# The last stage of an attention and expert kernel: one chain of roots split in two and woven into the work around it

## The edit

The root chain (variance plus epsilon, root, reciprocal, one Newton step) is done twice, for tiles 0 to 9 and for tiles 10 to 15. VectorE's instructions of the end stage are put into one hand-written order in which the steps of both chains stand between sums, statistics, centrings and one chunk's output. On ScalarE the first root stands ahead of the normalisations, the second between the eighth and the ninth of them. The first chunk that ScalarE normalises is now also the first to be stored. Each centring raises the semaphore `centred` by itself.

```diff
--- before.py
+++ after.py
@@ -58,7 +58,7 @@
 
     CHUNKS = ((8, 10), (0, 4), (4, 8), (12, 16), (10, 12))
     NORM_ACT, NORM_DVE = (1, 2, 0), (3, 4)
-    ACT_TILES = slice(0, 10)
+    ROOT_TILES = (slice(0, 10), slice(10, NT))
     SA, CA, GA, SB, CB, GB = range(MODS)
 
     ctx = ExitStack()
@@ -462,7 +462,7 @@
             for s in (0, 2, 4):
                 load_rows(sp, s)
             out_tiles = out.rearrange("b (t p) n -> p (b t) n", p=P)
-            for count, s in enumerate(NORM_DVE + NORM_ACT):
+            for count, s in enumerate(NORM_ACT[:1] + NORM_DVE + NORM_ACT[1:]):
                 lo, hi = CHUNKS[s]
                 sp.wait_ge(out_made, count + 1)
                 sp.dma_start(out_tiles[:, lo:hi, :], hn[:, lo:hi, :]).then_inc(st_out, 16)
@@ -788,10 +788,15 @@
             for s in (1, 3):
                 load_rows(act, s)
 
-            act.wait_ge(fin_var, 1)
-            nc.scalar.activation(nwt[:, 2, :], nwt[:, 0, :], ACT.Sqrt).then_inc(fin_root, 1)
+            def root_of(k):
+                part = ROOT_TILES[k]
+                act.wait_ge(fin_var, k + 1)
+                nc.scalar.activation(nwt[:, 2, part], nwt[:, 0, part], ACT.Sqrt).then_inc(fin_root, 1)
+            root_of(0)
             act.wait_ge(fin_stats, 1)
             for s in NORM_ACT:
+                if s == NORM_ACT[-1]:
+                    root_of(1)
                 for t in range(*CHUNKS[s]):
                     nc.scalar.activation(hn[:, t, :], hn[:, t, :], ACT.Identity, scale=rstd[:, t:t + 1],
                                          bias=rv[:, SPARE, t:t + 1]).then_inc(fin_norm, 1)
@@ -1595,59 +1600,95 @@
                     y_bases(e + 1)
 
 
+            def summed(s):
+                lo, hi = CHUNKS[s]
+                dve.wait_ge(ld_y[s], 16)
+                v.tensor_tensor(hn[:, lo:hi, :], y_got[:, lo:hi, 0, :], y_got[:, lo:hi, 1, :], op=ALU.add
+                                ).then_inc(fin_sum, 1)
+
+            def counted(s):
+                dve.wait_ge(fin_sum, s + 1)
+                for t in range(*CHUNKS[s]):
+                    last = v.bn_stats(stats[:, t, :], hn[:, t, :])
+                last.then_inc(fin_stat, 1)
+
             def merged(s):
                 dve.wait_ge(fin_stat, s + 1)
                 for t in range(*CHUNKS[s]):
                     last = v.bn_aggr(mv[:, t, :], stats[:, t, :])
                 last.then_inc(fin_main, 1)
 
-            for s, (lo, hi) in enumerate(CHUNKS):
-                dve.wait_ge(ld_y[s], 16)
-                v.tensor_tensor(hn[:, lo:hi, :], y_got[:, lo:hi, 0, :], y_got[:, lo:hi, 1, :], op=ALU.add
-                                ).then_inc(fin_sum, 1)
+            def centred_tile(t, s):
+                dve.wait_ge(fin_main, s + 1)
+                v.scalar_tensor_tensor(hn[:, t, :], hn[:, t, :], mv[:, t, 0:1], ggb[:, t // TPB, :],
+                                       op0=ALU.subtract, op1=ALU.mult).then_inc(centred, 1)
+
+            def variance_of(k, chunks):
+                part = ROOT_TILES[k]
+                dve.wait_ge(fin_main, chunks)
+                v.tensor_scalar(nwt[:, 0, part], mv[:, part, 1], EPS, None, op0=ALU.add).then_inc(fin_var, 1)
+
+            def refined(k, j):
+
+                part = ROOT_TILES[k]
+                var, z, a = nwt[:, 0, part], nwt[:, 1, part], nwt[:, 2, part]
+                if j == 0:
+                    dve.wait_ge(fin_root, k + 1)
+                    ins = v.reciprocal(z, a)
+                else:
+                    dve.wait_ge(fin_chain, 4 * k + j)
+                    if j == 1:
+                        ins = v.tensor_tensor(a, z, z, op=ALU.mult)
+                    elif j == 2:
+                        ins = v.scalar_tensor_tensor(a, a, -0.5, var, op0=ALU.mult, op1=ALU.mult)
+                    else:
+                        ins = v.scalar_tensor_tensor(rstd[:, part], a, 1.5, z, op0=ALU.add, op1=ALU.mult)
+                ins.then_inc(fin_chain, 1)
+
+            for s in range(3):
+                summed(s)
                 if s >= 1:
                     merged(s - 1)
-                dve.wait_ge(fin_sum, s + 1)
-                for t in range(lo, hi):
-                    last = v.bn_stats(stats[:, t, :], hn[:, t, :])
-                last.then_inc(fin_stat, 1)
-
-            def centre(s):
-
-                dve.wait_ge(fin_main, s + 1)
-                for t in range(*CHUNKS[s]):
-                    last = v.scalar_tensor_tensor(hn[:, t, :], hn[:, t, :], mv[:, t, 0:1], ggb[:, t // TPB, :],
-                                                  op0=ALU.subtract, op1=ALU.mult)
-                last.then_inc(centred, 1)
+                counted(s)
+            summed(3)
+            merged(2)
+            counted(3)
+            variance_of(0, 3)
+            summed(4)
+            refined(0, 0)
+            merged(3)
+            refined(0, 1)
+            counted(4)
+            refined(0, 2)
             dve.wait_ge(ggb_made, 2)
+            centred_tile(12, 3)
+            refined(0, 3)
+            merged(4)
+            part = ROOT_TILES[0]
+            dve.wait_ge(fin_chain, 4)
+            v.scalar_tensor_tensor(rv[:, SPARE, part], mv[:, part, 0], -1.0, rstd[:, part],
+                                   op0=ALU.mult, op1=ALU.mult).then_inc(fin_stats, 1)
+            centred_tile(13, 3)
+            variance_of(1, len(CHUNKS))
             dve.wait_ge(xg_made, B)
-            centre(NORM_DVE[0])
-            merged(len(CHUNKS) - 1)
-            dve.wait_ge(fin_main, len(CHUNKS))
-            var, z, a = nwt[:, 0, :], nwt[:, 1, :], nwt[:, 2, :]
-            v.tensor_scalar(var, mv[:, :, 1], EPS, None, op0=ALU.add).then_inc(fin_var, 1)
-            centre(NORM_DVE[1])
-            dve.wait_ge(fin_root, 1)
-            v.reciprocal(z, a).then_inc(fin_chain, 1)
-            dve.wait_ge(fin_chain, 1)
-            v.tensor_tensor(a, z, z, op=ALU.mult).then_inc(fin_chain, 1)
-            dve.wait_ge(fin_chain, 2)
-            v.scalar_tensor_tensor(a, a, -0.5, var, op0=ALU.mult, op1=ALU.mult).then_inc(fin_chain, 1)
-            dve.wait_ge(fin_chain, 3)
-            v.scalar_tensor_tensor(rstd[:, :], a, 1.5, z, op0=ALU.add, op1=ALU.mult).then_inc(fin_chain, 1)
-            dve.wait_ge(fin_chain, 4)
-            v.scalar_tensor_tensor(rv[:, SPARE, ACT_TILES], mv[:, ACT_TILES, 0], -1.0, rstd[:, ACT_TILES],
-                                   op0=ALU.mult, op1=ALU.mult).then_inc(fin_stats, 1)
-            dve.wait_ge(centred, len(NORM_DVE))
+            centred_tile(14, 3)
+            centred_tile(15, 3)
+            refined(1, 0)
+            centred_tile(10, 4)
+            refined(1, 1)
+            centred_tile(11, 4)
+            refined(1, 2)
+            to_output(dve, NORM_ACT[0], (fin_norm, 4), 1)
+            refined(1, 3)
+            dve.wait_ge(fin_chain, 8)
+            dve.wait_ge(centred, 6)
             for s in NORM_DVE:
                 for t in range(*CHUNKS[s]):
                     last = v.scalar_tensor_tensor(hn[:, t, :], hn[:, t, :], rstd[:, t:t + 1], xr[:, t, :],
                                                   op0=ALU.mult, op1=ALU.add)
                 last.then_inc(out_made, 1)
-            normed_ = 0
-            for count, s in enumerate(NORM_ACT):
-                normed_ += CHUNKS[s][1] - CHUNKS[s][0]
-                to_output(dve, s, (fin_norm, normed_), count + 1)
+            to_output(dve, NORM_ACT[1], (fin_norm, 8), 2)
+            to_output(dve, NORM_ACT[2], (fin_norm, 10), 3)
 
 
 # ---- launch: one core; inputs and outputs as the reference has them ----
```

## The program it belongs to

```python
def _layer_norm(x, gamma, beta):
    mu = jnp.mean(x, axis=-1, keepdims=True)
    var = jnp.mean((x - mu) ** 2, axis=-1, keepdims=True)
    return (x - mu) * jax.lax.rsqrt(var + EPS) * gamma + beta
...
out = jnp.zeros_like(x).at[tok.reshape(-1)].add((y * gate[..., None]).reshape(-1, H))
out = out.reshape(B, S, H) + hidden_states
return _layer_norm(out, gamma, beta)
...
x = x + ga * _L0_attn_ref(h, ...)
h = _layernorm(x, axis=-1) * (1 + cb) + sb
x = x + gb * _L0_ffn_ref(h, ...)
```

## Where the time went without the edit

| | us |
|---|---|
| median of 3 runs | 431.92 |
| lowest, highest | 431.39, 432.51 |
| time of the profiled execution | 432.35 |
| its span in the profile | 430.5 |
| DVE busy, share of the span | 336.8, 78% |
| ACT busy, share of the span | 282.7, 66% |

### Profiler output for the unedited kernel

How to read it: one execution, slowest core, us unless ns; L and a number is a source line. 1 busy time by engine, 2 the same in 40 slices (tenths; PEclk the granted TensorE clock), 3 DMA queues, 4 the chain that set the end, 5 groups by cost and what they waited for, 6 DMA issues and landing times.

```text
span 430.5 us, 8125 instructions
## 1 busy us (share of the span) xinstructions
PE 370.5 (86%) x2577; PEld 321.0 (75%) x2577; DVE 336.8 (78%) x1310; ACT 282.7 (66%) x852; POOL 200.8 (47%) x219
## 2 busy tenths in 40 slices
PE   8988999999999999999999999998856577999200
PEld 2766799999998998999899899888755444887100
DVE  4878988899899899999999989977677783352167
ACT  3577888888888888897898798886410222655103
POOL 4052534953762673574466345355230027776500
PEclk9989999999999999999999999999959858999855
DMA  9898000000000000000000000000099104450063
GB/s 180 227 364 172 1 2 1 2 1 2 1 2 2 1 2 2 1 2 1 2 1 2 2 1 2 0 2 2 8 285 295 3 8 48 48 30 25 0 195 98
DMA packets 35274, 21.74 MB, mean 51 GB/s; under 512 B 16632, under 2 KB 32392, under 8 KB 35104
## 3 DMA queue, kind: packets, MB, share of 16 engines
q1 hardware_dynamic: 31680, 18.19, 16.0%
q0 software_dynamic: 1280, 1.67, 3.8%
q10 hardware_dynamic: 2272, 1.38, 1.1%
HBM read 16.64 MB, written 5.57 MB: 52 GB/s over the span
## 4 chain that ended last, share of the span: by engine, by line
PE 63%; DVE 16%; ACT 7%; DMA 6%; issue 3%; POOL 2%; POOLq 0%; SPq 0%; ACTq 0%; DVEq 0%
PE banks L865 15%; PE banks L867 14%; PE banks L866 14%; PE banks L906 8%; PE banks L1104 4%; ACT S L669 3%; DVE kT L1296 2%; PE banks L1038 2%; DMA wqk<-in_L_attn_Wq_dram 2%; DMA y_got<-ye_dram 1%; DVE S L1291 1%; ACT pT L682 1%; DVE pT L1296 1%; DMA mod<-mod_dram 1%; PE banks L806 1%
## 5 line engine op out<-in xcount | busy, mean ns | idle before, releaser
L554 POOL TENSOR_TENSOR S<-S,rowinv 128x512 f32<-128x512 f32 x64 | 94.0, 1469 | 125.6 <-DVE rowinv L1318 125.6
L669 ACT ACTIVATE S<-S,rowmin 128x128 f32<-128x128 f32 (+1 forms) x256 | 113.5, 447 | 36.6 <-DVE rowmin L1291 36.6
L1291 DVE CUSTOM_DVE_ANT_0 S<-banks,bias_sb 128x128 f32<-128x128 f32 (+1 forms) x256 | 75.9, 353 | 12.6 <-PE banks L867 12.6
L1296 DVE TENSOR_TENSOR pT<-banks,pT 128x512 fp32r<-128x512 f32 x96 | 65.6, 684 | 5.8 <-ACT pT L682 5.5
L906 PE MATMUL banks<-ident,S 128*128 128x128 f32 x384 | 57.7, 272 | 3.1 <-DVE pT L1296 3.1
L682 ACT ACTIVATE pT<-banks 128x512 fp32r<-128x512 f32 x96 | 56.2, 585 | 1.4 <-PE banks L906 1.4
L669 ACT ACTIVATION_READ_ACCUMULATOR S<-S,rowmin 128x1 f32 x256 | 48.9, 191 | 0.0
L906 PEld LDWEIGHTS banks<-ident,S 128*128 128x128 f32 x384 | 44.1, 140 | 4.2 <-DVE pT L1296 3.8
L1296 DVE TENSOR_TENSOR u_r<-banks,u_r 128x512 fp32r<-128x512 f32 x64 | 43.5, 679 | 3.2 <-ACT u_r L694 3.0
L1296 DVE TENSOR_TENSOR kT<-banks,kT 128x512 fp32r<-128x512 f32 x64 | 42.6, 685 | 2.3 <-ACT kT L712 1.2
L865 PE MATMUL banks<-kT,hTq 128*128 128x512 f32 x96 | 41.1, 428 | 3.5 <-DVE rowmin L1291 3.3
(11 more groups left out here) (278 smaller groups left out, 880.1 us busy)
## 6 DMA issues: line engine op xcount, KB each, us to landing
mod<-mod_dram SPq DMA_DIRECT2D x1, 2304.0 KB, 12.5
bias_sb<-band_dram SPq DMA_DIRECT2D x4, 512.0 KB, 8.1
y_got<-in_L_ffn_W_dram SPq DMA_DIRECT2D x1, 2048.0 KB, 14.6
ye_dram<-zeros SPq DMA_DIRECT2D x1, 1024.0 KB, 14.7
h_dram<-hn SPq DMA_DIRECT2D x1, 1024.0 KB, 6.7
ye_dram<-hn SPq DMA_DIRECT2D x1, 1024.0 KB, 8.8
y_got<-ye_dram ACTq DMA_DIRECT2D x2, 512.0 KB, 6.3
xr<-in_L_attn_x_dram SPq DMA_DIRECT2D x1, 768.0 KB, 8.4
```

What stands on the lines that cost most here:

```text
L554: t_(part, part, rowinv[:, r, HG * k:HG * k + HG].unsqueeze(2) .to_broadcast([P, HG, hi - lo]), op=ALU.mult).then_inc(normed, 1)
L669: nc.scalar.activation(part, part, ACT.Exp, scale=-1.0, bias=rowmin[:, r, k:k + 1], accum_out=rowsum[:, r, k:k + 1]).then_inc(expd, 1)
L1291: v.tensor_tensor_reduce(out=dst, in0=src, in1=row, scale=-1.0, scalar=3e38, op0=ALU.add, op1=ALU.min, accum_out=rowmin[:, r, col:col + 1] ...
L1296: return v.tensor_tensor(dst, src, high.bitcast(f32), op=ALU.subtract)
```

## A guess before measuring

The prediction took VectorE to set the end of the kernel's last 16 us. Its 2.6 us idle less 0.15 us saved made 2.4 us more than the kernel before: 434.3 us, range 433.0 to 435.4.

## Measured

The kernel now needs 0.58% more time.

| | before | after |
|---|---|---|
| median of 20 runs each, us | 430.78 | 433.44 |
| ratio after to before (95% interval) | | 1.0058 (1.0042 to 1.0074) |
| span of the profiled execution, us | 430.5 | 431.0 |
| DVE busy, us | 336.8 | 336.6 |
| start of the sum of tiles 12 to 15, us | 417.03 | 415.56 |

What follows compares the result with a forecast made beforehand.

Steps and rivals of the forecast that it cites:

- Who sets the end before: Kernel's last 16 us: VectorE sets the end, almost without a gap from first sum to last addition at 427.69 us.
- ScalarE begins earlier: End stage: the VectorE row that lets ScalarE begin moves from 422.48 us to about 420.7 us.
- The root is late: ScalarE's second root, behind eight normalisations: start 0.2 us later, 3.2 us of normalisations, 0.21 us root, until about 424.3 us.
- VectorE's work until then: Before the second reciprocal: three centrings and a variance, about 1.0 us; VectorE stands there from about 421.7 us, idling 2.6 us.
- What the split and the weave give or take: VectorE's end stage: five more operations cost 0.5 us; hidden dependences save 0.4, output waits about 0.25; 0.15 us less.
- The sum: On the path ending the run: 2.6 us idle minus 0.15 us saved, 2.4 us more, 0.6%.
- The case against: End stage: earlier ScalarE start and hidden dependences save more, root wait shorter; about 432 us; chance of within 0.3%: 0.12.

## Review

### Why the prediction was right

The main cause of the 0.58% (interval 0.42% to 0.74%) is one wait: VectorE, which before the change waits for ScalarE's normalisations for only 0.42 us in this stage, now stands 2.49 us at the second chain's reciprocal, because the root that it needs is queued on ScalarE behind eight normalisations. Moving only that root changed the wait and, with it, the stretch from the sum of tiles 12 to 15 to the last addition (10.66 us before the change):

| the second root stands | wait at the reciprocal, us | the stretch, us | ratio to before (95% interval) |
|---|---|---|---|
| after two normalisations | 0.18 | 10.29 | 0.9994 (0.9972 to 1.0016) |
| after four | 0.95 | 11.04 | 0.9996 (0.9974 to 1.0017) |
| after eight (the change) | 2.49 | 12.58 | 1.0058 (1.0042 to 1.0074) |
| after ten | 3.26 | 13.34 | 1.0052 (1.0028 to 1.0076) |

The ratio of the change is from a comparison of its own, and the other three have one set of runs of the kernel before in common. From row to row the stretch grows by 0.75, 1.54 and 0.76 us, and the wait by 0.77, 1.54 and 0.77 us: each normalisation ahead of the root puts its 0.385 us on the end of the run. With the root left after eight and the first chunk's output moved ahead of the second chain on VectorE, the waits fell to 0.55 us in all, the stretch to 11.13 us and the ratio to 0.9992 (0.9969 to 1.0014).

Point by point:

- **Who sets the end before.** The prediction said that VectorE runs almost without a gap to its last addition. That holds but for 0.42 us; the chain of waits there goes through ScalarE's first eight normalisations too, during which VectorE had other work.
- **ScalarE begins earlier.** The prediction moved its start signal, VectorE's operation that makes the bias `rv`, forward by 422.48 - 420.7 = 1.8 us; measured in the stretch it came 5.45 - 3.46 = 1.99 us earlier. Right.
- **The root is late.** Forecast: 0.2 us to ScalarE's start, eight normalisations in 3.2 us, the root in 0.21 us, 3.6 us in all after the start signal begins. Measured: the second reciprocal, which needs that root, starts 422.50 - 419.02 = 3.48 us after it. The root's input is ready at 419.49 us and waits 2.79 us for its turn, although nothing but the order holds it. The Trainium skill, "PSUM — Partial Sum Buffer", section "Engine vs sequencer instructions", says that the queues of ScalarE and VectorE are strictly first in, first out; this trace agrees on both sides, since VectorE too stood at the reciprocal while the centring of tile 10, right behind it and with its inputs ready, waited with it.
- **VectorE's work until then.** Forecast: about 1.0 us from the start signal to the reciprocal. Measured: 420.00 - 419.02 = 0.98 us. The forecast idle time was 2.6 us, the measured one 2.49 us.
- **What the split and the weave give or take.** This term was mis-sized: 0.15 us saved was forecast, 2.49 - 1.92 = 0.57 us was measured. The price of five more small operations was put at 0.5 us, and the hiding of dependences was to give 0.4 us back. In the trace before, the variance step (420.96 to 421.05 us) and the chain up to the first scaled tile (421.57 to 422.57 us) take 0.09 + 1.00 = 1.09 us of VectorE's time; after, the eleven steps of two chains take, from start to next start, 0.39 us for the first chain, 0.46 us for the second and 0.14 us for both variances, 0.99 us. Nearly twice the steps cost no more than the six before, whose last five stood one right behind the other. The rest is mainly two short gaps ahead of outputs before the change, 0.22 and 0.20 us (424.37 against 422.57 + 1.58, and 425.90 against 425.09 + 0.61, with the unhindered paces of the profile after), which are gone; the prediction had 0.25 us for them.
- **The sum.** Forecast 2.6 - 0.15 = 2.4 us more, in the trace 1.92 us, in the times 0.0058 x 430.78 = 2.5 us with an interval from 1.8 to 3.2 us. The traces account for the lower part of that interval; whether the runs hold another half microsecond is open. It is not in the two traces' end stages. So the mechanism is shown, but that 2.4 comes so close to 2.5 is partly luck: the trace bears out 1.92 us of it. The forecast time of 434.3 us, range 433.0 to 435.4, was that sum on top of 431.92 us, the median of three runs; the 20 runs put the kernel before at 430.78 us, and the changed one came out at 433.44 us.
- **The case against.** As the way to no loss the prediction named an earlier start of ScalarE and hidden dependences that save more than forecast, with a shorter wait at the root. With the root after two normalisations that is what happened: a wait of 0.18 us and a stretch 0.37 us shorter than before. After four the wait of 0.95 us outweighs the savings, the stretch is 0.38 us longer than before, and the times show no loss clear of their interval; with eight ahead of it the wait is more than four times the savings.

### What to carry to other kernels

When a short step on a helper engine feeds the engine that sets the end, count two times from the same event: what stands ahead of the step in the helper's queue, and what the other engine has to do until it needs the result; the difference is added to the run. Either side can be mended: move the step forward in the helper's queue, or put independent work ahead of its consumer. Splitting the dependent chain and weaving it into long operations was free of itself here (eleven steps in 0.99 us against six in 1.09 us), so judge such a change by its handovers and not by its number of instructions.

### What the runs showed of the hardware

A small VectorE operation costs far less time between unrelated operations than its row suggests. After the change the rows of the first chain last 0.14 to 0.22 us each, but the next operation starts 0.05 to 0.14 us after their own start: the bias `rv` starts at 419.02 us and lasts 0.14 us, and the centring behind it starts at 419.07 us. Where each step needs the one right before it, as in the kernel with the first output moved ahead of the second chain, they stand 0.20 us apart and more (421.46, 421.69, 421.89, 422.09, 422.29 us). The Trainium skill, "VectorE: DVE Perf Modes", section "The DRAIN you can't avoid", says of a row of eight copies that a semaphore after each costs nothing extra. These rows do not contradict it, since the woven operations raise a semaphore each too: on 128x6 elements the reciprocal and the two steps behind it take 0.11, 0.08 and 0.08 us where others stand between them. They show another cost, that of waiting for one's neighbour: the same three steps take 0.23, 0.20 and 0.20 us when each is the input of the very next. The same section says that a next operation that is not held starts earlier than the end of the flush behind each operation, and the woven rows agree in that the next one starts before their reported end.
